# The front of a WKV + mixture-of-experts kernel: another form of y, Silu, and another order of splits, routing and gather

**Profile.** One profiled execution on the slowest core, in us unless ns is written; L12 is line 12 of the kernel. 1 busy time (PEld: TensorE's weight loads), 2 busy tenths in 40 slices (PEclk: granted clock), 3 DMA queues, 4 the chain that ended last, 5 costly groups with the idle time before them and its releaser, 6 DMA issues.

```text
span 1217.1 us, 19911 instructions
## 1 busy us (share of the span) xinstructions
PE 1046.1 (86%) x6227; PEld 960.5 (79%) x6227; DVE 979.5 (80%) x1447; ACT 733.6 (60%) x1146; POOL 683.7 (56%) x691
## 2 busy tenths in 40 slices
PE   0157886888867987999999999999999999999965
PEld 0156776777766877999999999999999999999952
DVE  5799899998999755887878878878788788787833
ACT  3463453543434225877878778778787787787730
POOL 6667677675767351456465554564565545646430
PEclk9977889868888998999999999999999999999987
DMA  7011011110010148899999999999998999999638
GB/s 262 30 40 37 20 52 51 37 54 19 34 54 1 38 150 284 245 275 268 270 282 262 278 275 262 276 272 275 270 269 273 274 263 276 276 268 281 151 63 297
DMA packets 81147, 224.07 MB, mean 184 GB/s; under 512 B 11104, under 2 KB 11232, under 8 KB 80992
## 3 DMA queue, kind: packets, MB, share of 16 engines
q1 hardware_dynamic: 58688, 168.85, 41.7%
q0 software_dynamic: 22432, 54.88, 20.2%
HBM read 184.03 MB, written 39.67 MB: 184 GB/s over the span
## 4 chain that ended last, share of the span: by engine, by line
PE 66%; DVE 19%; issue 9%; ACT 2%; POOL 2%; DMA 2%; DVEq 0%; SPq 0%; POOLq 0%; ACTq 0%
PE bank L1471 20%; PE bank L1484 14%; PE bank L1513 11%; PE bank L1515 7%; PE bank L1341 4%; PE bank L1461 2%; DVE eq L947 2%; DVE slot1h L993 2%; PE bank L1552 1%; DVE st L823 1%; DVE pp L1002 1%; DVE bb L1030 1%; PE bank L1493 1%; PE bank L1462 1%; DVE e L1062 1%
## 5 line engine op out<-in xcount | busy, mean ns | idle before, releaser
L542 POOL DMA_INDIRECT y_rows<-rows,si x128 | 224.9, 1757 | 293.1 <-issue 188.4
L1471 PE MATMUL bank<-whi_gu,xp 128*128 128x352 f32 x1024 | 262.0, 328 | 0.0
L1212 DVE TENSOR_TENSOR wlo_gu<-raw_gu,whi_gu 128x1408 fp32r<-128x1408 f32 x128 | 207.1, 1618 | 32.8 <-ACT whi_gu L700 32.8
L1471 PEld LDWEIGHTS bank<-whi_gu,xp 128*128 128x128 f32 x1024 | 181.1, 189 | 0.0
L700 ACT ACTIVATE whi_gu<-raw_gu 128x1408 fp32r<-128x1408 f32 x128 | 172.9, 1377 | 5.1 <-DVE gather_ids_b L1205 4.3
L1484 PE MATMUL bank<-whi_gu,xp 128*128 128x352 f32 x512 | 166.1, 327 | 2.0 <-DVE xp L1225 2.0
L1484 PE MATMUL bank<-wlo_gu,xp 128*128 128x352 f32 x512 | 165.8, 325 | 0.0
L1471 PE MATMUL bank<-wlo_gu,xp 128*128 128x352 f32 x512 | 165.4, 323 | 0.0
L1513 PE MATMUL bank<-whi_d,hp 128*128 128x512 f32 (+1 forms) x384 | 156.6, 408 | 2.1 <-DVE rows L1263 2.1
L1341 PE MATMUL bank<-hT_hi,sgu_hi 128*128 128x256 f32 (+1 forms) x384 | 119.5, 311 | 44.8 <-DVE th L841 44.8
L528 POOL DMA_INDIRECT xg<-hx_rows,gi x96 | 103.9, 1082 | 50.0 <-POOL gi L524 28.3
(11 more groups left out here) (213 smaller groups left out, 2711.5 us busy)
## 6 DMA issues: line engine op xcount, KB each, us to landing
raw_gu<-in_wgu SPq DMA_DIRECT2D x128, 704.0 KB, 5.6
raw_d<-in_wd SPq DMA_DIRECT2D x64, 512.0 KB, 4.3
raw_d<-in_wd SPq DMA_DIRECT2D x64, 192.0 KB, 5.4
xall<-in_x SPq DMA_DIRECT2D x8, 512.0 KB, 4.2
v<-in_ctxv SPq DMA_DIRECT2D x8, 512.0 KB, 3.3
hx_rows<-kn SPq DMA_DIRECT2D x8, 512.0 KB, 2.8
y_rows<-xall SPq DMA_DIRECT2D x8, 512.0 KB, 3.6
xall<-y_rows SPq DMA_DIRECT2D x8, 512.0 KB, 6.9
```

What stands on the lines that cost most here:

```text
L542: pool.indirect_dma_start(out=y_dram[:, :], out_offset=bass.IndirectOffsetOnAxis(ap=si[s][h][:, :], axis=0), in_=from_rows, in_offset=None ...
L1212: V.tensor_tensor(wlo_gu[s][:, n * k:n * (k + 1), :], raw_gu[s][:, n * k:n * (k + 1), :], whi_gu[s][:, n * k:n * (k + 1), :].bitcast(F32), ...
L1471: r = mm(GA[:, q, 0:M], part_a(xp[of], P, k, s, half), w[s][:, k, q * M:(q + 1) * M], start=(k == 0 and n == 0), stop=(k == DC - 1 and n = ...
```

**Starting point.**

| What | Value |
|---|---|
| Median of 3 runs | 1218.37 us (1217.65 to 1218.51) |
| Profiled execution, its own time | 1218.8 us |
| Span in its profile | 1217.1 us |
| Whole span, busy: PE, DVE, ACT, POOL | 1046.1, 979.5, 733.6, 683.7 us |
| Window 219 to 268 us (front): PE, DVE, ACT, POOL busy | 38.85, 45.83, 21.88, 33.64 us of 49.00; granted clock 0.81 |
| Window 405 to 461 us (last batch to first pair): the same | 46.38, 35.14, 15.97, 21.46 us of 56.00; granted clock 0.96 |
| Window 482 to 1130 us (pairs of experts): the same | 648.00, 527.27, 501.47, 356.05 us of 648.00; granted clock 1.00 |

**Task.**

```
x = x + wkv(time_decay, time_first, layernorm(x), ctx)     # 8 batches x 256 tokens x 512
    per token:  q  = max(pp, u+k);  y = (e^(pp-q) aa + e^(u+k-q) v) / (e^(pp-q) bb + e^(u+k-q))
                q2 = max(pp+w, k);  aa = e^(pp+w-q2) aa + e^(k-q2) v;  bb likewise with 1;  pp = q2
h = layernorm(x)
scores = softmax(h @ gate.T)                 # 64 experts in 8 groups
keep the 3 best groups, then the 6 best experts; weight = score
slot = position of the token in its expert, at most 191 (capacity 192; later ones share the last slot)
y = sum over the 6 of weight * Wd(silu(Wg h) * (Wu h))     # 352 wide, per expert
x = x + y + Sd(silu(Sg h) * (Su h))          # shared expert, 704 wide
```

**Patch.**

- y is no longer a quotient of two sums that both carry an exponential of u+k-q. With X = exp(min(u + k - pp, 40)) it is v + (a - v b)/(b + X). The context v reaches the residual by a DMA of GpSimd's queue that adds it to x in SBUF; VectorE forms the rest. GpSimd keeps one large operation, the bound of the exponent (`bound`); the differences, the product e2b*v and the others are VectorE's or gone.
- The shared expert's activation is Silu instead of Tanh, so each m takes one product on VectorE instead of two. Two table sets of ScalarE are loaded by name in each step.
- The order of VectorE's, GpSimd's, ScalarE's and TensorE's pieces in a step is another; the y transposes stand ahead of up product 3.
- After the last batch VectorE routes first and multiplies the shared products later; GpSimd splits m = 0 to 3 and then gathers, VectorE splits m = 4 and 5; the weights of expert 0 are loaded early into another buffer and split ahead of the tables; the second half of the first rows is turned into other PSUM banks.

```diff
+        raw_first = spare[:, 0:DC * 2 * M].rearrange("p (k m) -> p k m", k=DC)
+
+        def raw_of(e, s):
+            return raw_first if isinstance(e, int) and e == 0 else raw_gu[s]
...
@@ -329,23 +340,27 @@
                     store_y(i - 2)
 
             front_steps(sp, step, end=2)
...
+            sp.wait_ge(S["y_half"], 16 * 4)
+            load_gu(raw_first, 0, 0)
             store_y(BATCH - 2)
             store_gate(BATCH - 1)
...
 
             sp.wait_ge(S["up_done"], 6 * BATCH)
-            load_gu(0)
-            load_gu(1)
+            load_gu(raw_gu[1], 1, 1)
+            sp.wait_ge(S["wgu_in00"], 16)
+            sp.wait_ge(S["wgu_in01"], 16)
+            load_gu(raw_gu[0], 2, 0)
...
@@ -455,12 +469,6 @@
                 nc.gpsimd.tensor_tensor(shid_lo[0:w, m, :], th[0:w, m, :], shid_hi[0:w, m, :].bitcast(F32),
                                         ALU.subtract).then_inc(S["split_done"], 1)
 
-            def differences(i):
-
-                pool.wait_ge(S["pp_ready"], i + 1)
-                nc.gpsimd.tensor_tensor(e2b[:, :, 1:PAD], kb[:, :, 1:PAD], pp[:, :, 1:PAD], ALU.subtract).then_inc(S["d2_ready"], 1)
-                nc.gpsimd.tensor_tensor(d3[:, :, :], pp[:, :, 0:SEQ], kb[:, :, 1:PAD], ALU.subtract).then_inc(S["d3_ready"], 1)
...
 
+            def add_context(i):
+
+                pool.wait_ge(S["kn_ready"], i + 1)
+                pool.dma_start(xall[:, bass.ds(NT * i, NT), :], ctxt[bass.ds(i, 1)].rearrange("b (t p) d -> p (b t) d", p=P),
+                               accum_op=ALU.add).then_inc(S["ctx_in"], 16)
+
+            def bound(i):
+
+                pool.wait_ge(S["a_ready"], i + 1)
+                hold(pool)
+                nc.gpsimd.tensor_scalar(d3[:, :, :], d3[:, :, :], FAR, NEG, ALU.min, ALU.max).then_inc(S["d3_ready"], 1)
+
             def step(i):
                 some = not is_first(i)
-                mul = lambda to, a, b: nc.gpsimd.tensor_tensor(to, a, b, ALU.mult)
-                pool.wait_ge(S["v_in"], 16 * (i + 1))
-                pool.wait_ge(S["inject_ready"], i + 1)
-                mul(e2bv[:, :, 1:PAD], e2b[:, :, 1:PAD], v[:, :, :]).then_inc(S["injv_ready"], 1)
                 if not is_last(i):
                     norm(mv1, rstd1, shift1, "stat1", "rstd1_ready", i + 1, 2 * i + 1)
-                pool.wait_ge(S["e2_ready"], i + 1)
-                pool.wait_ge(S["injv_ready"], i + 1)
-                mul(v[:, :, :], d3[:, :, :], v[:, :, :]).then_inc(S["n2_ready"], 1)
-                pool.wait_ge(S["aa_ready"], i + 1)
-                mul(e1[:, :, :], e1[:, :, :], aa[:, :, 0:SEQ]).then_inc(S["num_step"], 1)
-                pool.wait_ge(S["num_step"], i + 1)
-                nc.gpsimd.tensor_tensor(e1[:, :, :], e1[:, :, :], v[:, :, :], ALU.add).then_inc(S["num_ready"], 1)
-                pool.wait_ge(S["r0_ready"], i + 1)
-                mul(bb[:, :, 0:SEQ], bb[:, :, 0:SEQ], d3[:, :, :]).then_inc(S["t_ready"], 1)
                 if not some:
 
                     pool.wait_ge(S["shi_done"], 1)
                     nc.gpsimd.tensor_tensor(sgu_lo[:, 0, :], sgu_raw[:, 0, :], sgu_hi[:, 0, :].bitcast(F32),
                                             ALU.subtract).then_inc(S["slo_done"], 1)
                 if some:
-                    token_numbers(i - 1)
                     split(i - 1, 0)
                     split(i - 1, 1)
...
+                if some:
+                    token_numbers(i - 1)
+                    for m in range(2, 4):
+                        split(i - 1, m)
                 if not is_last(i):
-                    differences(i + 1)
-                if some:
-                    for m in range(2, 6):
+                    bound(i + 1)
+                if some:
+                    for m in range(4, 6):
                         split(i - 1, m)
-
-            differences(0)
+                if not is_last(i):
+                    add_context(i + 1)
+
+            bound(0)
+            add_context(0)
...
         def _(act):
+            nc.scalar.preload_act_table_set(LOGS)
             act.wait_ge(S["params"], 32)
             nc.scalar.activation(wdec[:, :], wdec[:, :], ACT.Exp).then_inc(S["act_const"], 1)
...
                 if some:
                     softmax_exp(i - 1)
 
-                act.wait_ge(S["e1_min"], i + 1)
-                nc.scalar.activation(e1[:, :, :], e1[:, :, :], ACT.Exp).then_inc(S["e1_ready"], 1)
-                for g in range(DC):
-                    c = nc.scalar.activation(d3[:, g, :], d3[:, g, :], ACT.Relu, bias=nufirst[:, g:g + 1])
-                c.then_inc(S["relu_done"], 1)
-                act.wait_ge(S["relu_done"], i + 1)
-                nc.scalar.activation(d3[:, :, :], d3[:, :, :], ACT.Exp, scale=-1.0).then_inc(S["e2_ready"], 1)
-                if some:
-                    tanh(i - 1, 0)
+                act.wait_ge(S["d3_ready"], i + 1)
+                if any_yet(i):
+                    act.wait_ge(S["y_tr"], i)
+                nc.scalar.activation(e1[:, :, :], d3[:, :, :], ACT.Exp).then_inc(S["x_ready"], 1)
                 if not last:
                     if any_yet(16 * i):
                         act.wait_ge(S["h_out"], 16 * i)
                     normalise(i + 1, kn, rstd1, shift1, "rstd1_ready", "kn_ready")
 
                 act.wait_ge(S["den_ready"], i + 1)
-                act.wait_ge(S["n2_ready"], i + 1)
-                nc.scalar.activation(d3[:, :, :], bb[:, :, 0:SEQ], ACT.Ln).then_inc(S["ln_ready"], 1)
+                act.wait_ge(S["wkv_step"], WKV_STEPS * i + 2)
+                nc.scalar.activation(e1b[:, :, 1:PAD], e1[:, :, :], ACT.Ln).then_inc(S["ln_ready"], 1)
                 act.wait_ge(S["ln_ready"], i + 1)
-                nc.scalar.activation(d3[:, :, :], d3[:, :, :], ACT.Exp, scale=-1.0).then_inc(S["r0_ready"], 1)
-                if some:
-                    tanh(i - 1, 1)
-                    split(i - 1, 0)
+                nc.scalar.activation(e1b[:, :, 1:PAD], e1b[:, :, 1:PAD], ACT.Exp, scale=-1.0).then_inc(S["r0_ready"], 1)
+                if some:
+                    nc.scalar.preload_act_table_set(SILUS)
+                    silu(i - 1, 0)
                 if not last:
                     evac_k(i + 1)
                 if not some:
                     for k in range(DC):
                         shared_high(k)
                 if some:
-                    tanh(i - 1, 2)
...
@@ -760,15 +766,20 @@
                 nc.scalar.activation(rows[of][:, s, :], RA[:, :], ACT.Copy)
                 nc.scalar.activation(row_low[s * SB:(s + 1) * SB, :], RB[(1 - s) * SB:(2 - s) * SB, :], ACT.Copy).then_inc(S["rowcopy_done"], 1)
 
-            tanh(BATCH - 1, 0)
-            for m in range(1, 6):
-                tanh(BATCH - 1, m)
+            nc.scalar.preload_act_table_set(SILUS)
+            silu(BATCH - 1, 0)
+            for m in range(1, 4):
+                silu(BATCH - 1, m)
+                split(BATCH - 1, m - 1)
+            overflow(BATCH - 1)
+            act.wait_ge(S["h_out"], 16 * BATCH)
+            act.wait_ge(S["gate_done"], BATCH)
+            for k in range(NW):
+                whi(0, 0, k)
+            for m in range(4, 6):
+                silu(BATCH - 1, m)
                 split(BATCH - 1, m - 1)
             split(BATCH - 1, 5)
-            overflow(BATCH - 1)
-            act.wait_ge(S["tables_ready"], 1)
-            for k in range(NW):
-                whi(0, 0, k)
...
@@ -830,15 +841,16 @@
                 r.then_inc(S[ready], 1)
 
 
-            def product_tanh(j, m):
+            def product(j, m):
                 w = SC[m][1]
                 dve.wait_ge(S["th_ready"], 6 * j + m + 1)
-                V.scalar_tensor_tensor(th[0:w, m, :], th[0:w, m, :], 1.0, UP[m % 2][0:w, 0:SEQ], ALU.add, ALU.mult).then_inc(S["shid_done"], 1)
-
-            def product(j, m):
+                V.tensor_tensor(th[0:w, m, :], th[0:w, m, :], UP[m % 2][0:w, SEQ:2 * SEQ], ALU.mult).then_inc(S["hid_done"], 1)
+
+            def low_last(m):
+
                 w = SC[m][1]
-                dve.wait_ge(S["shid_done"], 6 * j + m + 1)
-                V.scalar_tensor_tensor(th[0:w, m, :], th[0:w, m, :], 0.5, UP[m % 2][0:w, SEQ:2 * SEQ], ALU.mult, ALU.mult).then_inc(S["hid_done"], 1)
+                dve.wait_ge(S["split_step"], 6 * (BATCH - 1) + m + 1)
+                V.tensor_tensor(shid_lo[0:w, m, :], th[0:w, m, :], shid_hi[0:w, m, :].bitcast(F32), ALU.subtract).then_inc(S["split_done"], 1)
...
+                V.tensor_tensor(e2b[:, :, 1:PAD], kb[:, :, 1:PAD], pp[:, :, 1:PAD], ALU.subtract).then_inc(S["d2_ready"], 1)
+                for g in range(DC):
+                    r = V.scalar_tensor_tensor(d3[:, g, :], kb[:, g, 1:PAD], ufirst[:, g:g + 1], pp[:, g, 0:SEQ], ALU.add, ALU.subtract)
+                r.then_inc(S["a_ready"], 1)
...
@@ -1020,87 +1036,82 @@
                 if not last:
                     aggregate(mv1, "stat1", 2 * i + 2)
 
-                dve.wait_ge(S["d3_ready"], i + 1)
-                for g in range(DC):
```

(184 more changed lines are left out.)

23 lines of the change are left out of this document (9 added, 14 removed).

**Effect.** The edit saved 4.2% of the run time.

The changed kernel takes 1166.74 us (median of 4 runs, 1165.71 to 1168.84) against 1218.44 us for the kernel before in the same comparison: a ratio of 0.9576, 95% interval 0.956 to 0.9593. The profiled execution took 1165.93 us, its span is 1164.3 us.

The account below looks back on a forecast made before the run. VectorE was taken to bound the front's batches, busy 45.8 of 49 us, partly standing still; 42 (seven batches) + 8 (first batch) + 7 (before the first expert product) = 57 us off 1218, so 1161 us, range 1138 to 1192.

Parts of the forecast that it names:

- five stops a batch: VectorE standing still beside GpSimd's two-input operations: five stops of 1.5 to 2.2 us, near 9 us a batch, 7 to go.
- VectorE's own work even: VectorE gives up L1025, four large operations, six half products; takes up eight of 1.21 us and four quarter-batch ones: no net change.
- y transposes earlier, about 1 us a batch: In each batch, the y transposes placed ahead of the fourth up product save about 1 us more.
- TensorE, then nearly full, gives back 2 us a batch: In each batch, TensorE becomes nearly full and should give back 2 us, leaving a fall of about 6 us.
- The first batches: First batch, without routing: its chain drops GpSimd's differences and stopped operations, 8 us; later batches about 6 us each.
- the tail: Last hT to first expert product, 53 us: early routing hides tables, gather, weight split; TensorE needs 35 to 40; 7 us off.
- 42 us for seven batches: The front's batches, 50.1 us each before: each falls by about 6 us, 42 us over 7 batches.

**Why the total came close though several of its terms were mis-sized.**

**The main cause is shown: VectorE stood still beside GpSimd.** The change takes seven large two-input operations a batch from GpSimd. With five of them narrowed in the kernel before, and not one instruction of VectorE's loop changed, the time fell from 1216.4 to 1155.0 us, more than the change brings; VectorE's busy time in a batch fell by 8.4 us there and its idle time didn't fall. With five dead ones added to the changed kernel it rose from 1166.7 to 1207.7 us, though no engine had to wait for their result; VectorE's busy time in a batch rose by 6.9 us and the batch by 6.6. In both directions VectorE instructions with two inputs in SBUF changed their length, by up to 2.2 us. This is also what the Trainium skill states (SBUF — State Buffer, "Who interferes with whom"): a VectorE instruction with two SBUF inputs contends with a GpSimd instruction that reads SBUF, and the one that issues second waits the other out. The traces agree: in the kernel before an addition of 1.21 us took 3.42; GpSimd's had started 0.2 us ahead of it, and it ended 1.1 us behind GpSimd's end. They also show a two-input scan stopped, 3.87 us for 2.30.

**Two terms inside VectorE's busy time were mis-sized, and they offset each other.** The prediction counted five stops a batch, near 9 us, 7 of them to go, and called VectorE's own work even. Its busy time in a batch fell by 6.7 us (46.95 to 40.23), which looks like those 7, but the own work isn't even. It takes up eight operations of 1.22 us and four of 0.47, 11.6 us, and gives up four of 1.21, four of 0.34 and six of 0.41, 8.7 us: an estimate of 2.9 us more, from the durations where nothing stretches them. So some 9.6 us of stopped time went, net. The instructions that could be followed (the addition to bb, the product with rsum, the group comparison and the two comparisons of the choices) had held 7.9 us; the running count of tokens (1.03 to 0.18 us, twice a batch) and the twelve comparisons of the slots (0.40 to 0.27 us each), which stood beside GpSimd's two differences and its splits, held about 3 more; and nearly 2 us of new stops came, the largest of them at the numbering of tokens (0.70 us for 0.15), the last tokens (0.53 for 0.27, twice) and the scan of the running maximum (2.63 for 2.29). That the busy time fell as forecast is in part luck. The Silu form's single product is 2.45 us of what the own work gives up. With a second operation per product put back the changed kernel took 1192.3 us, 25.5 more, 3.4 a batch; the part of a batch in which the chain runs over VectorE grew from 19.4 to 22.3 us and TensorE's part from 25.0 to 25.6.

**The step "y transposes earlier, about 1 us a batch" fits VectorE's wait for y, and not what the place is worth now.** That wait, before and after:

```profile
249.68 1.28 DVE L1076 TENSOR_TENSOR xall<-xall,bank 128x512 f32 x2 [2.55 <-PE bank L1402]
```

```profile
256.66 1.29 DVE L1084 TENSOR_TENSOR xall<-xall,bank 128x512 f32 x2 [1.51 <-PE bank L1406]
```

It fell by 1.0 us. With the transposes alone put back behind the fourth up product the changed kernel took 1189.65 us: 3.3 us a batch. In the kernel before, the routing pieces stood ahead of y on VectorE and covered part of the up product; in the new order VectorE reaches y sooner and would only wait longer (4.41 us) for TensorE.

**The step "TensorE, then nearly full, gives back 2 us a batch" has the size about right and the reason wrong.** One new wait of VectorE is about as long as forecast:

```profile
240.41 0.69 DVE L876 TENSOR_TENSOR xall<-xall,bank 128x512 f32 x1 [2.02 <-PE bank L1358]
```

VectorE takes the first down product right behind the scan of bb and waits 2.0 us for it; what this wait costs by itself wasn't tried. On VectorE's own timeline the batch adds up: 6.7 us less busy, 1.0 less for y, 2.0 more for this product, 5.7 in all (50.12 to 44.46). But TensorE isn't nearly full: it waits about 7.1 us in every batch, and then has 25 us without a gap. TensorE's waits of the changed kernel, 80 to 345 us (us in total, times, longest):

```profile
PE bank L1376 <- DVE ovf L993: 42.6, 6, 7.2
...
PE bank L1346 <- DVE th L847: 5.8, 6, 1.0
```

Its chain in the batch:

```profile
231.42 3.65 PE bank L1422 x16
235.07 5.19 PE bank L1358 x18
240.25 1.47 PE bank L1385 x24
241.73 5.94 PE bank L1346 x48
247.67 4.14 PE bank L1358 x18
251.81 0.88 PE bank L1333 x8
252.68 2.88 PE bank L1346 x24
255.56 0.89 PE bank L1406 x8
```

The overflow transpose (L1376) stands in program order ahead of the logits and waits for VectorE's positions; behind it stand logits, a down product, tables, two up products, a down product, the transposes of the next batch's rows, a third up product, and only then y. The chain of the batch is thus 25 us of TensorE's block plus 19.5 us of VectorE's, in turn. In the first VectorE is still busy for 21.3 us; in the second TensorE is idle half of the time. That another place of this transpose would shorten the batch is argued from the chain; no run tried it. What the wait does to the clock shows in the stretches of the same batch (the number ahead of the last two is the granted clock):

```profile
224.00:231.00 7.00, 0.48 (x1) 0.18 (x1) 6.93 (x19) 2.79 (x5) 4.90 (x6) 0.70 0.26 84
231.40:235.00 3.60, 3.58 (x17) 3.60 (x18) 3.60 (x12) 3.60 (x8) 2.01 (x2) 0.50 0.27 105
235.10:240.20 5.10, 5.10 (x20) 3.89 (x20) 3.29 (x6) 2.12 (x6) 3.15 (x4) 0.81 0.65 103
247.70:251.80 4.10, 4.10 (x20) 3.30 (x19) 3.89 (x11) 2.13 (x3) 0.00 (x0) 1.00 0.39 128
```

After seven us of almost no work the logits ran at a granted clock of 0.50, the lower level (1.2 GHz), and a down product of the same size took 5.19 us behind them (granted clock 0.81) and 4.14 later at 1.00 (2.4 GHz).

**The first batches:** the y of the first arrived 10.3 us earlier (38.97 against 49.23), forecast were 8. The second gained 10.8 us more, where 6 were forecast; its chain in the changed kernel holds no down product yet, and it took 39.8 us instead of the later 44.5.

**The step that failed is the tail: 7 us forecast, 1.5 measured.** It was said that early routing would hide tables and gather behind 35 to 40 us of TensorE's products. TensorE alone needs more than that. The stretch in the kernel before and in the changed one (start:end and length in us, then first TensorE's busy time):

```profile
407.67:461.10 53.43, 43.71 (x302) 38.26 (x301) 32.60 (x99) 13.89 (x32) 20.17 (x25) 0.96 0.38 131
```

```profile
356.80:408.70 51.90, 45.21 (x302) 39.39 (x302) 32.20 (x97) 15.07 (x33) 19.76 (x23) 0.93 0.42 148
```

It was busy for 43.7 us of 53.4 before and for 45.2 of 51.9 after, where its products for the last batch ran from 358.19 to 404.42, 46.2 us. The last two down products there took 5.98 and 4.40 us, the first at a granted clock of 0.71 behind a wait of 1.8 us. The other side of the race gained little too. Routing first did bring the tables only 4.6 us earlier after the last hT (32.6 us instead of 37.2), because positions and one-hot tables still wait for TensorE's turn, and most of that was lost again behind them. GpSimd's copy of the indices took 1.70 us beside VectorE's subtraction of expert 0's weights, where it had taken 0.30. And the last part of the gather landed in 5.61 us instead of 3.89, since 2.9 MB of weights (experts 1 and 2) now stream beside it, where the two loads at this place stood ahead of it before: with these loads held back it landed in 3.90. With the down products cut to a third the stretch took 51.6 us instead of 51.9, and with those loads held back as well 49.9. What remains is mostly the path from tables to the gather's landing.

Forecast were 42 us for seven batches, 8 for the first and 7 for the tail, 57 in all. Measured in the two chains: 40.6 (10.8 in the second batch, 29.9 in the six others up to the last hT), 10.3 and 1.5, together 52.4 us. The first two batches gave 7 us more than forecast, the six others 6 and the tail 5.5 less; that the total is only about 5 us short is in part luck.

**What to carry to other kernels.**

Compare each short instruction's time with the same form elsewhere in the trace: here the one that was longer than an instruction with eight times its elements was stopped, not working, and GpSimd beside it was the reason. Moving elementwise work off a busy VectorE to GpSimd was no gain in this kernel, where both read two SBUF inputs; fewer operations, even with VectorE taking nearly all of them, were. Count the own work and the stops apart: the sum of the two can come out as forecast with both wrong. Before a stretch is said to hide behind an engine, read that engine's busy time in it. And before an engine is called full, look at its longest wait in a batch.

**What was unexpected.**

- Narrowing five operations of GpSimd brings more than the whole change: 61 us (9.3 of them in the first batch, where GpSimd's own time counts too) against 51.7 us.
- 2.45 us of added VectorE operations cost 3.4 us a batch. Part of it is new stops: GpSimd's splits came to lie beside other two-input operations, which took 707 instead of 535 ns.
- The last part of a gather of rows landed in 3.9 us with 2.9 MB of weight loads held back and in 5.6 us beside them.
- The stops go the other way too: GpSimd's copy of the gather's indices took 1.70 us beside a VectorE subtraction, and 0.30 without.
